# A four-layer transformer kernel: experts in pairs, POOL-weighted biases, moved early products, and small moves in the other stages

## The chip, the cores and the metric

The kernel runs on one core of a Trainium2 chip. The metric is the device time of one execution in microseconds, as the median of a few runs; lower is better. Engines are named as in the profile: PE (TensorE), DVE (VectorE), ACT (ScalarE), POOL (GpSimd), SP (SyncE).

## The reference, cut to what matters

Input x is 32 samples of 128 tokens by 144 features, with a condition vector per sample. Four layers follow each other: a rotation of a 64-dimensional subspace; an attention over heads with an MLP; the same with an RMS norm and normed queries and keys; an attention with a mixture of four experts. In code, for what the change touches:

```python
# layer 0
U, _ = qr(P)                       # 144 x 64
A = skew(silu(cond) @ W.T + b)     # 64 x 64 for each sample
R = expm(A)
x = x + ((x @ U) @ R - x @ U) @ U.T
# layer 1 attends among the 16 heads of each token
attn = softmax(einsum('nthd,ntkd->nthk', q * scale, k))
out = einsum('nthk,ntkd->nthd', attn, v)
# layer 3: each token takes the best two of four experts
logits = xf @ w_gate
gates = softmax(top_k(logits, 2)); cw = gates at their experts, 0 elsewhere
hmid = gelu(einsum('tc,ech->eth', xf, w1) + b1)       # 144 -> 576 for each expert
eo = einsum('eth,ehc->etc', hmid, w2) + b2            # 576 -> 144
x = x + g_mlp * einsum('te,etc->tc', cw, eo)
```

The kernel computes all four experts for all tokens and weights them by cw.

## The kernel before, in words

Each stage is a block of its own, with one program for each engine; semaphores order them. Inside a stage a step function is called for each sample (attention) or group of four samples (MLP, experts), and each call issues work of several samples at different depths. An engine's order is the order in which the step function is written.

**First block (lines 228 to 638).** A loop over i from 0 to 65 runs an elimination (the Gram matrix am) and, two behind it, a second one (hm), each step a chain PE, DVE, ACT, PE. Its matmuls are on lines 488, 491 and 497. Beside it, PE works off the matrix exponentials of 32 matrices in 22 units of eight parts (`part`, line 431), three or four parts a step from i = 14 (`FIRST`, `parts`); ACT copies each unit out (`unit`), POOL adds (line 282). The function `early` holds the early products: at i = 4 and 5 the skew matrices from the condition (lines 444, 445), at 7 and 8 the modulation vectors (454, 455), at 11 their transposes. For each of four groups of 32 PSUM partitions it issues the product with 128 rows and then that with 17 rows, which holds the bias. SP sends the skew matrices through memory to get them in another layout, and loads x and the weights when the early products are done, since x and the weights reuse their space. ACT makes the high parts of the split weights at i = 40 to 53 (`copy_at`, line 391); POOL makes the low parts of a whole layer at once, behind the loop (313, 314). Nine groups of four transposes of x (`turned`, 515) stand behind the loop, each copied out by ACT (402). Last come ACT's tanh on the gates (403), two transfers of the gates (255, 256), and a barrier.

**Rotation (lines 641 to 735)** and **stage h, the attention of layer 1 (lines 754 to 953)**. In stage h, DVE does most of it: products of q and k (895), their sum (906), the maximum (912), the subtraction (899), ACT the exponential into `prob` (842), POOL the product with v (862), PE the sum over keys by 16 matmuls with the identity (813), DVE the sum of the exponentials (909), its reciprocal (915) and the scaling (921). DVE also scales and shifts normalized x after the transpose (902, 903). An output goes through memory and back to be laid out anew (877, 879).

**Attention of layers 2 and 3 (`attention`)** and **MLP of layers 1 and 2 (`mlp`)**. In the attention DVE copies the transposed q pieces out (1299); PE reuses the bank for k (1098). In layer 2 three small steps on the sum of squares stand ahead of that copy (1290, 1294, 1296), and ACT's exponential (1201) and POOL's Newton steps (1245 to 1257) follow from them. In `mlp`, PE makes the first layer of a group in five tiles of 128, 128, 128, 128 and 64 hidden columns (`fc1`, 1422 to 1425: four matmuls of 512 columns each, since weights and inputs are split into high and low parts), into four banks in turn; ACT applies GELU (1510); then the transposes for a later group (1446, 1450); then the second layer (`fc2`, 1435: for each of four samples five matmuls of 144 columns, the fifth of 65 rows, which are the last 64 hidden columns and a row of ones for the bias).

**Experts (`mlp(2)`)**. The same for four experts a group. PE's order is fc1(0), fc1(1), logits (1458, 1459), fc2(0), fc1(2), transposes, fc2(1), fc1(3), fc2(2), fc2(3). DVE weights each expert's result by the gate while it adds it up (`take`, 1576 and 1580), in two banks for all experts, then multiplies by the modulation gate (1654) and adds to x (1656). POOL only makes the low parts of the input (1529, 1532). The routing weights take twelve small steps on DVE and an exponential on ACT (1496).

## Time and profile before

| | us |
|---|---|
| median of 3 runs | 1724.35 (1721.11 to 1727.78) |
| the profiled execution | 1725.25 |
| its span in the profile | 1723.5 |
| PE busy | 1416.8 (82%) |
| DVE busy | 1132.0 (66%) |
| ACT busy | 746.9 (43%) |
| POOL busy | 624.4 (36%) |

The span is what lies between the first and the last instruction of the profile; the execution's own time is 1.75 us more. The busy shares are means over eight stages. In the rows further down, "L1435" is line 1435 of the kernel; "out<-in" are names of tiles; "128*128 128x144" is the shape of the weights in PE (rows times columns) and of the moving data; an f32 matmul leaves two records, and each of `fc1`'s leaves one. What stands in brackets or behind a bar is the idle time of the engine before the instruction and what ended it. PEclk is the clock that was granted to PE, 1.00 being 2.4 GHz and 0.50 being 1.2 GHz.

### The profile page before, as it was taken

What the parts mean: (1) busy time and instruction counts of PE and PEld (TensorE: products, weight loads), DVE (VectorE), ACT (ScalarE), POOL (GpSimd) and SP (SyncE); (2) the same over time, 40 slices, a digit from 0 to 9 for tenths busy, and PEclk for the clock granted to TensorE, in tenths of its full rate; (3) what the DMA queues carried; (4) which work ended last, traced back from release to release, by engine and by line L of the source; (5) the groups of instructions that cost most, each with busy time, mean ns of one, the idle gap of its engine ahead of it and who ended that gap; (6) DMA issues with size and microseconds to landing.
All of it is one profiled execution on the core that took longest, in us unless ns stands there. A gap on an engine that the chain in (4) does not pass through costs nothing. (4 is left out here: it accounts for less than half of the span.)

```text
span 1723.5 us, 38066 instructions
## 1 busy us (share of the span) xinstructions
PE 1416.8 (82%) x13241; PEld 1114.6 (65%) x13241; DVE 1132.0 (66%) x3366; ACT 746.9 (43%) x1703; POOL 624.4 (36%) x953
## 2 busy tenths in 40 slices
PE   6888668787884983788888589499999699999998
PEld 1266437676663772566666477367777588888887
DVE  2378489999995675788888655678887533333321
ACT  1136311111111322787888333289998333333332
POOL 0042525555553232777776132234444200000000
PEclk9989778999997996799999799699999899999999
DMA  2330111111112001000000100100000000000000
GB/s 94 110 132 2 52 62 16 16 17 15 17 17 67 1 0 55 2 2 0 0 0 2 56 1 0 56 2 1 0 0 2 1 8 8 8 5 2 8 8 14
DMA packets 85838, 37.08 MB, mean 22 GB/s; under 512 B 70028, under 2 KB 82896, under 8 KB 84437
## 3 DMA queue, kind: packets, MB, share of 16 engines
q1 hardware_dynamic: 85014, 33.22, 7.4%
q10 hardware_dynamic: 720, 2.50, 0.4%
q8 instruction: 63, 1.03, 0.2%
q14 instruction: 41, 0.34, 0.1%
HBM read 30.35 MB, written 5.35 MB: 21 GB/s over the span
## 5 line engine op out<-in xcount | busy, mean ns | idle before, releaser
L1510 ACT ACTIVATE m_hid<-bank 128x512 f32<-128x512 f32 (+1 forms) x240 | 141.0, 597 | 285.8 <-PE bank L1425 285.6
L1435 PE MATMUL bank<-w_main,m_hid 128*128 128x144 f32 x1536 | 232.1, 296 | 9.0 <-DVE m_upd L1580 6.3
L1435 PEld LDWEIGHTS bank<-w_main,m_hid 128*128 128x128 f32 x1536 | 211.6, 197 | 14.2 <-ACT m_hid L1510 4.6
L862 POOL TENSOR_TENSOR h_pv_prod<-h_prob,h_v 128x2304 f32<-128x2304 f32 x32 | 146.0, 4562 | 124.3 <-ACT h_prob L842 123.8
L1529 POOL TENSOR_TENSOR m_lo<-m_h,m_hi 128x512 fp32r<-128x512 f32 x24 | 31.1, 1297 | 403.6 <-ACT m_hi L1492 403.6
L1284 DVE TENSOR_REDUCE a_rmax<-bank 128x8 f32<-128x1024 f32 x128 | 156.3, 1221 | 28.9 <-PE bank L1058 26.5
L813 PE MATMUL bank<-h_pv_prod,ident 128*128 128x144 f32 x1024 | 147.4, 308 | 2.9 <-POOL h_pv_prod L862 2.9
L813 PEld LDWEIGHTS bank<-h_pv_prod,ident 128*128 128x128 f32 x1024 | 144.7, 211 | 4.5 <-POOL h_pv_prod L862 3.4
L1580 DVE SCALAR_TENSOR_TENSOR m_upd<-bank,m_wts,m_upd 128x144 f32<-128x144 f32 x96 | 30.8, 363 | 175.1 <-PE bank L1435 175.1
L1164 ACT ACTIVATE a_pt<-bank 128x512 f32<-128x512 f32 x256 | 136.1, 579 | 8.3 <-PE bank L1069 8.3
L1422 PE MATMUL bank<-m_hi,w_hi 128*128 128x512 f32 (+1 forms) x240 | 100.0, 417 | 0.0
L1423 PE MATMUL bank<-m_hi,w_lo 128*128 128x512 f32 (+1 forms) x240 | 96.4, 402 | 0.0
L1425 PE MATMUL bank<-m_hi,w_st 128*128 128x512 f32 (+1 forms) x240 | 96.2, 401 | 0.0
L1424 PE MATMUL bank<-m_lo,w_hi 128*128 128x512 f32 (+1 forms) x240 | 96.0, 400 | 0.0
L1265 POOL TENSOR_TENSOR a_stack<-a_rest,a_stack 128x144 bf16<-128x144 f32 x128 | 58.1, 477 | 100.5 <-ACT a_stack L1215 100.0
L1066 PE MATMUL bank<-a_qs,a_ks 54*128 54x128 bf16 x1024 | 77.1, 224 | 9.5 <-ACT a_pt L1164 9.4
L895 DVE TENSOR_TENSOR h_qk_prod<-h_qk 128x2304 f32<-128x2304 f32 x32 | 81.7, 2553 | 4.6 <-ACT h_qk L847 4.6
L1204 ACT COPY a_ks<-bank 128x1024 bf16<-128x1024 bf16 x64 | 64.8, 1012 | 45.4 <-PE bank L1098 45.4
L906 DVE TENSOR_REDUCE h_score<-h_qk_prod 128x256 f32<-128x2304 f32 x32 | 81.0, 2530 | 0.0
L1435 PE MATMUL bank<-w_last,m_hid 65*128 65x144 f32 x384 | 80.7, 292 | 0.0
L1069 PE MATMUL bank<-a_neg_t,a_pick 64*128 64x128 bf16 x1024 | 76.3, 222 | 0.0
L1090 PE MATMUL bank<-a_pt,a_va 128*32 128x128 f32 x2048 | 69.7, 277 | 6.6 <-ACT a_pt L1164 6.6
(359 smaller groups left out, 3530.4 us busy)
## 6 DMA issues: line engine op xcount, KB each, us to landing
gate_all<-gates_dram SPq DMA_DIRECT2D x6, 2304.0 KB, 8.7
x_all<-in_x SPq DMA_DIRECT2D x1, 2304.0 KB, 9.9
turned<-h_out SPq DMA_DIRECT2D x32, 72.0 KB, 5.7
h_y<-turned SPq DMA_DIRECT2D x32, 72.0 KB, 1.8
out<-x_all SPq DMA_DIRECT2D x8, 288.0 KB, 2.4
gate_all<-in_skew SPq DMA_DIRECT2D x1, 2048.0 KB
gate_all<-in_split SPq DMA_DIRECT2D x1, 1368.0 KB
gate_all<-in_stack SPq DMA_DIRECT2D x1, 1368.0 KB
```

The source lines that it names most:

```text
L813: mm = nc.tensor.matmul(b_sum[w][:, 0:D], ident[:, :], pv_prod[:, w, k, :, :].rearrange("p h d -> p (h d)"), start=(k == 0), stop=(k == H ...
L862: nc.gpsimd.tensor_tensor(pv_prod[:, u, :, :, :], prob[:, u, :, :].rearrange("p h k -> p k h").unsqueeze(3).to_broadcast([P, H, H, DH]), v ...
L895: nc.vector.tensor_tensor(qk_prod[:, :, :, :], heads[:, 0].unsqueeze(2).to_broadcast([P, H, H, DH]), heads[:, 1].unsqueeze(1).to_broadcast ...
L906: nc.vector.tensor_reduce(score[:, w, :, :], qk_prod[:, :, :, :], AX.X, ALU.add).then_inc(S["score_done"], 1)
L1164: nc.scalar.activation(pt[:, w, 8 * half + c:8 * half + 8:2, :], b_st[c][:, :].rearrange("p (h t) -> p h t", t=T), ACT.Exp, scale=SM).then ...
L1284: nc.vector.tensor_reduce(rmax[:, 8 * half:8 * half + 8].rearrange("p (j c) -> p c j", c=2), s_pair, AX.X, ALU.max).then_inc(S["max_done"], 1)
L1422: nc.tensor.matmul(dst, w_hi[l][:, c], hi[:, u, 0, :], start=True, stop=False)
L1423: nc.tensor.matmul(dst, w_lo[l][:, c], hi[:, u, 0, :], start=False, stop=False)
L1424: nc.tensor.matmul(dst, w_hi[l][:, c], lo[:, u, :], start=False, stop=False)
L1425: nc.tensor.matmul(dst, w_st[l][:, c], hi[:, u, 1, :], start=False, stop=True).then_inc(S["fc1_mm"], 1)
L1435: mm = nc.tensor.matmul(b_fc2[s // 2][:, (s % 2) * D:(s % 2 + 1) * D], hid[0:k, e % 2 if experts > 1 else u, m, s * T:(s + 1) * T], wt, st ...
L1510: nc.scalar.activation(hid[0:width(m), e % 2 if experts > 1 else u, m, :], bank_of(u, e, m)[0:width(m), :], gelu).then_inc(S["gelu_done"], 1)
```

## The change

**Experts.** A function `experts` takes the place of `mlp(2)`. The last 64 hidden columns of experts 0 and 1 (and of 2 and 3) share one tile of 128 columns, so a pair has nine tiles. In the second layer the two halves of that tile are multiplied as two matmuls of 64 rows (rows 0 to 63 and 64 to 127 of PE) into two banks. The first layer has two banks in turn where it had four; the second layer has four where it had two, one for each expert of a pair and half of a group. The second layer of the second pair runs in the next step. The row of ones and the bias row are gone: POOL multiplies the four bias vectors by the routing weights and adds them (seven instructions a group), and DVE's first sum starts from that.

**First block.** The early products move to i = 9, 10, 12, 13 and 15, and run over the groups of 32 partitions inside, over the 128 and 17 rows outside. The exponentials start at i = 20, with four parts in each step. The transposes of x and their copies move into the loop (every third step from i = 36, one bank). POOL makes the low parts of the weights in fourteen pieces, between its additions. The split weights of layer 3 are loaded in ten transfers in place of two, to bring the pairs' columns together.

**Stage h.** ACT writes the exponential as a tenth element beside nine products, so the 16 matmuls also sum it (160 columns in place of 144), and DVE takes the reciprocal from PSUM. DVE weighs 4 of 16 keys, POOL 12. The scale-and-shift moves from DVE to ACT. Mean and variance are written for two samples at once.

**Attention of layer 2, MLPs.** The copy of the q pieces moves ahead of the small steps. The transposes of `mlp` move behind the second layer; its variances are computed for four samples at once.

```diff
-                FIRST = 14
+                FIRST = 20
...
-                    for _ in range(4 if i % 2 else 3):
+                    for _ in range(4):
...
+                turn_at = {36 + 3 * g: g for g in range(9)}
...
+                        def low_part(n):
+                            l, which, cols = copied[n]
+                            high = (w_hi, w_st)[which][l][:, cols]
+                            pool.wait_ge(hi_done, n + 1)
+                            nc.gpsimd.tensor_tensor((w_lo, w_st)[which][l][:, cols], w_raw[l][:, which, cols], high, ALU.subtract).then_inc(lo_done, 1)
...
                         for k in range(DOUBLINGS - 1):
+                            if k == 1:
+                                pool.wait_ge(x_in, 16)
+                                nc.gpsimd.tensor_copy(x_tail[:, :, :], x_all[:, :, P:D]).then_inc(xtail_done, 1)
                             for h in range(2):
                                 pool.wait_ge(unit_ev, 9 + 2 * k + h)
                                 cos = sc_of[(k + 1) % 2][:, :, 1, :]
                                 add(cos, cos, i2[:, :], h, True).then_inc(unit_add, 1)
+                                if k:
+                                    low_part(2 * (k - 1) + h)
...
-                        for l in range(L):
-                            pool.wait_ge(hi_done, sum(2 * len(copied[m]) for m in range(l + 1)))
-                            nc.gpsimd.tensor_tensor(w_lo[l][:, :], w_raw[l][:, 0, :], w_hi[l][:, :], ALU.subtract).then_inc(lo_done, 1)
-                            nc.gpsimd.tensor_tensor(w_st[l][:, :], w_raw[l][:, 1, :], w_st[l][:, :], ALU.subtract).then_inc(lo_done, 1)
...
-                            if i in (4, 5):
-                                if i == 4:
+                            if i in (9, 10):
+                                x = i - 9
+                                if i == 9:
                                     pe.wait_ge(sc_done, 2)
                                     pe.wait_ge(skew_in, 32)
-                                for n in range(4):
-                                    cols = slice((4 * (i - 4) + n) * 512, (4 * (i - 4) + n + 1) * 512)
-                                    dst = pair45[n * B:(n + 1) * B, (i - 4) * 512:(i - 3) * 512]
-                                    nc.tensor.matmul(dst, sc0[:, :], sk0[:, cols], start=True, stop=False)
-                                    mm = nc.tensor.matmul(dst, sc1[:, :], sk1[:, cols], start=False, stop=True)
+                                for k, (sc, sk) in enumerate(((sc0, sk0), (sc1, sk1))):
+                                    for n in range(4):
+                                        cols = slice((4 * x + n) * 512, (4 * x + n + 1) * 512)
+                                        mm = nc.tensor.matmul(pair45[n * B:(n + 1) * B, x * 512:(x + 1) * 512], sc[:, :], sk[:, cols], start=k == 0, stop=k == 1)
                                 mm.then_inc(raw_mm, 1)
...
+                            if i in turn_at:
+                                untangle(turn_at[i])
...
+            def weigh(eng, u, k):
+                n = k.stop - k.start
+                return eng.tensor_tensor(pv_prod[:, u, k, :, 0:DH], pv_prod[:, u, k, :, DH].unsqueeze(3).to_broadcast([P, n, H, DH]),
+                                         vv[:, u, k.start * DH:k.stop * DH].rearrange("p (k d) -> p k d", d=DH).unsqueeze(2).to_broadcast([P, n, H, DH]), ALU.mult)
...
+                                if k == POOL_KEYS:
+                                    pe.wait_ge(S["pv_rest"], b)
+                                mm = nc.tensor.matmul(b_sum[w][:, 0:H * (DH + 1)], ident[:, :], pv_prod[:, w, k, :, :].rearrange("p h d -> p (h d)"), start=(k == 0), stop=(k == H - 1))
...
                                 act.wait_ge(S["pv_done"], b + 1)
+                                act.wait_ge(S["pv_rest"], b + 1)
                             nc.scalar.copy(vv[:, u, :], b_mm[:, 2 * D:3 * D]).then_inc(S["v_copied"], 1)
...
+                        if has(b, -1):
+                            dve.wait_ge(S["exp_done"], b)
+                            weigh(nc.vector, w, slice(POOL_KEYS, H)).then_inc(S["pv_rest"], 1)
...
-                            if second:
+                            if second and experts > 1:
                                 transposes()
...
                             if products:
                                 fc2(experts - 1)
+                            if second and experts == 1:
+                                transposes()
...
+                b_fc1 = [bank[2], bank[3]]
+                b_fc2 = [[bank[4], bank[5]], [bank[6], bank[7]]]
...
+                            def fc1(p):
+                                for j in (TILES - 1, *range(TILES - 1)):
+                                    i = p * TILES + (j + 1) % TILES
+                                    if not isinstance(n, int) or n or i >= 2:
+                                        pe.wait_ge(S["set"], 1)
+                                        pe.wait_ge(S["gelu_done"], n * 2 * TILES + i - 1)
+                                    dst = b_fc1[i % 2][:, :]
...
+                            def fc2(f, p):
+                                pe.wait_ge(S["gelu_done"], (f + 1) * TILES)
+                                for half in range(2):
+                                    if not isinstance(f, int) or f:
+                                        pe.wait_ge(S["upd_done"], f * 4 + 2 * half - 2)
+                                    for s in (2 * half, 2 * half + 1):
+                                        dst = [b_fc2[half][e][:, (s % 2) * D:(s % 2 + 1) * D] for e in range(2)]
+                                        for e in range(2):
+                                            r = slice(64 * e, 64 * (e + 1))
+                                            nc.tensor.matmul(dst[e], hid[r, p, TILES - 1, s * T:(s + 1) * T], w_pair[r, p, :], start=True, stop=False)
+                                        for e in range(2):
+                                            for m in range(MT - 1):
+                                                o = off2 + ((2 * p + e) * 4 + m) * D
+                                                mm = nc.tensor.matmul(dst[e], hid[:, p, e * (MT - 1) + m, s * T:(s + 1) * T], w_main[l][:, o:o + D], start=False, stop=m == MT - 2)
...
+                            if products:
+                                pe.wait_ge(S["lo_done"], 2 * n + 2)
+                                fc1(0)
+                            if late:
+                                fc2(2 * n - 1, 1)
+                            if products:
+                                fc1(1)
+                            if front:
...
+                            if products:
+                                fc2(2 * n, 0)
...
+                                for e in range(E):
+                                    to = term[:, :, :] if e else bias[:, w, :, :]
+                                    if e > 1:
+                                        pool.wait_ge(S["bias_sum"], (n + 1) * (E - 1) + e - 1)
+                                    nc.gpsimd.tensor_tensor(to, b2[:, e, :].unsqueeze(1).to_broadcast([P, G, D]), wts[:, w, :, e:e + 1].to_broadcast([P, G, D]), ALU.mult).then_inc(S["bias_term"], 1)
+                                    if e:
+                                        pool.wait_ge(S["bias_term"], (n + 1) * E + e + 1)
+                                        nc.gpsimd.tensor_tensor(bias[:, w, :, :], bias[:, w, :, :], term[:, :, :], ALU.add).then_inc(S["bias_sum"], 1)
```

Between PE's `if front:` and the last `if products:` stand the logits and then the transposes. ACT applies GELU to all eighteen tiles of a group and then makes the high part of the next input and the routing exponential.

## Rows read from the trace of the kernel before

**Rows 1.** Windows by stage: us, busy us (instructions) of each engine, granted PE clock, DMA share, GB/s.

```profile
0.00:208.60 208.60, 159.73 (x1209) 90.27 (x1209) 117.53 (x608) 69.93 (x212) 57.66 (x49) 0.92 0.21 70
...
237.90:547.70 309.80, 235.61 (x1408) 193.79 (x1408) 272.49 (x514) 46.87 (x160) 164.11 (x64) 0.89 0.14 15
...
670.00:970.00 300.00, 238.34 (x3616) 178.69 (x3616) 238.16 (x642) 227.64 (x545) 202.73 (x544) 0.90 0.03 9
...
1353.40:1723.50 370.10, 352.04 (x2112) 312.36 (x2112) 118.67 (x374) 121.39 (x191) 21.23 (x16) 0.94 0.02 7
```

**Rows 2.** Timeline of weight loads, 12 to 90 us: start us, us, instructions [idle before].

```profile
21.21 0.18 PEld L444 LDWEIGHTS bank<-gate_all,sc 128*32 128x32 f32 x2 [8.24 <-issue]
...
35.95 0.29 PEld L488 LDWEIGHTS bank<-am,ident 64*64 64x64 f32 x2 [1.66 <-issue]
...
74.12 0.28 PEld L488 LDWEIGHTS bank<-am,ident 64*64 64x64 f32 x2 [1.40 <-issue]
...
75.46 0.28 PEld L488 LDWEIGHTS bank<-am,ident 64*64 64x64 f32 x2 [0.62 <-DVE am L589]
...
77.47 0.28 PEld L488 LDWEIGHTS bank<-am,ident 64*64 64x64 f32 x2 [0.61 <-DVE am L589]
```

**Rows 3.** Timeline of all engines, 180 to 245 us, end of the first block.

```profile
201.07 5.97 POOL L314 TENSOR_TENSOR w_st<-gate_all,w_st 128x2736 fp32r<-128x2736 f32 x1
...
203.64 0.49 SPq L256 DMA_DIRECT2D gates_dram<-gts  x1
208.60 9.14 SPq L113 DMA_DIRECT2D gate_all<-gates_dram  x2
```

**Rows 4.** Timeline of DVE, 370 to 388 us, stage h.

```profile
372.93 2.55 DVE L895 TENSOR_TENSOR h_qk_prod<-h_qk 128x2304 f32<-128x2304 f32 x1
...
381.53 2.55 DVE L895 TENSOR_TENSOR h_qk_prod<-h_qk 128x2304 f32<-128x2304 f32 x1
384.00 0.42 DVE L899 TENSOR_TENSOR h_score<-h_score,h_top 128x256 f32<-128x256 f32 x1
384.34 0.41 DVE L902 TENSOR_SCALAR h_ht<-bank,mod 128x128 f32<-128x128 f32 x1
384.66 0.39 DVE L903 TENSOR_SCALAR h_ht<-bank,modt 16x128 f32<-16x128 f32 x1
```

**Rows 5.** Waits, 700 to 980 us: us in total, times, longest us.

```profile
PE bank L1098 <- DVE a_qs L1299: 28.2, 28, 1.5
```

**Rows 6.** Timeline of PE, 596 to 622 us, first MLP.

```profile
604.09 0.65 PE L1446 MATMUL bank<-ident,m_hn 128*128 128x128 f32 x4 [1.72 <-DVE m_hn_st L1603]
```

**Rows 7.** Timeline of PE, 1422 to 1468 us, experts.

```profile
1452.94 1.25 PE L1435 MATMUL bank<-w_main,m_hid 128*128 128x144 f32 x8 [0.74 <-DVE m_upd L1580]
...
1457.87 0.48 PE L1422 MATMUL bank<-m_hi,w_hi 128*128 128x512 f32 x1
...
1462.38 0.40 PE L1425 MATMUL bank<-m_hi,w_st 128*64 128x512 f32 x1
1462.62 0.39 PE L1422 MATMUL bank<-m_hi,w_hi 128*128 128x512 f32 x1
...
1467.27 0.28 PE L1458 MATMUL bank<-w_main,m_h 128*128 128x4 f32 x2
```

**Rows 8.** Timeline of PE, 760 to 771 us, attention.

```profile
761.27 1.08 PE L1090 MATMUL bank<-a_pt,a_va 128*32 128x128 f32 x32
```

**Rows 9.** Timeline of ACT, 1422 to 1468 us, experts.

```profile
1462.82 0.59 ACT L1510 ACTIVATE m_hid<-bank 64x512 f32<-64x512 f32 x1 [0.33 <-PE bank L1425]
```

**Rows 10.** Timeline of all engines, 180 to 245 us, rotation.

```profile
217.20 0.76 PE L689 MATMUL bank<-bm,zt 64*128 64x144 f32 x8
...
217.89 0.65 PE L671 MATMUL bank<-xt_main,u 128*64 128x256 f32 x4
```

**Rows 11.** Windows, the stretch behind the logits of one group.

```profile
1425.40:1429.50 4.10, 4.10 (x21) 4.10 (x21) 2.02 (x12) 0.22 (x1) 0.00 (x0) 0.58 0.00 0
```

**Rows 12.** The page's groups: busy us, mean ns of one | idle before.

```profile
L1529 POOL TENSOR_TENSOR m_lo<-m_h,m_hi 128x512 fp32r<-128x512 f32 x24 | 31.1, 1297 | 403.6 <-ACT m_hi L1492 403.6
```

More of the change, by code:

```diff
@@ L398, in _ @@
                         nc.scalar.copy(ct[:, 1, :], ct[:, 0, :]).then_inc(corr, 1)
-                        for g in range(9):
-                            act.wait_ge(xt_mm, g + 1)
-                            src = bank[4 + g % 4][:, :].rearrange("p (s c) -> p s c", c=T)
-                            nc.scalar.copy(xt_main[:, 4 * g:4 * g + 4, :] if g < 8 else xt_tail[:, :, :], src).then_inc(xt_ev, 1)
                         nc.scalar.activation(gts[2 * B:P, 0, :], gts[2 * B:P, 0, :], ACT.Tanh).then_inc(gate_ev, 1)
@@ L468, in early, with turned @@
                                     mm.then_inc(modt_mm, 1)
+                        def turned(g):
+                            if g == 0:
+                                pe.wait_ge(x_in, 16)
+                            if g:
+                                pe.wait_ge(xt_ev, g)
+                            if g == 8:
+                                pe.wait_ge(xtail_done, 1)
+                            for s in range(4):
+                                src = x_all[:, 4 * g + s, 0:P] if g < 8 else x_tail[:, 8 * s:8 * s + 8, :].rearrange("p b f -> p (b f)")
+                                mm = nc.tensor.transpose(bank[1][:, s * T:(s + 1) * T], src, ident[:, :])
+                            mm.then_inc(xt_mm, 1)
                         pe.wait_ge(pt_in, 32)
```

388 lines of the change are left out of this document (295 added, 93 removed).

## The prediction

> **What bounds the kernel now.** I read the windows by stage first [rows 1]. There is no single bound. The first block (Gram-Schmidt loop and matrix exponentials) takes 208.6 us with no engine full; stage h, the first attention, keeps DVE busy for 272.5 of 309.8 us; the second attention (670 to 970 us) fills nothing; in the experts PE works 352.0 of 370.1 us. So each stage is costed by itself, and the seven differences are added.
>
> Then the timelines. In the first block the loop stands still while PE makes the early products: eight matmuls of 512 columns begin at 21.21 us and end at 35.95, and with the second eight and the twelve of 432 columns the stretch ends at 74.12 [rows 2]. At full rate a loop step takes 77.47 - 75.46 = 2.0 us [rows 2]. The weight of 21.21 us is idle for 8.24 us ahead of it: the skew matrices arrive then. The block's end is a tail: POOL subtracts weights from 201.07 to 207.04 us, and the next block starts at 208.60, although the last gate transfer was issued at 203.64 [rows 3]. In stage h one batch takes 381.53 - 372.93 = 8.60 us on DVE [rows 4]. In the second attention PE waits for the copy of the q pieces, 28.2 us in 28 waits [rows 5]; in the MLPs for normalized x, 1.72 us in a group [rows 6]. In the experts a tile of the first layer takes (1467.27 - 1462.62)/5 = 0.93 us, the 64 wide one as long as the others, and a second layer of one expert (20 matmuls) 1457.87 - 1452.94 = 4.93 us, 0.246 each; the last expert's waits 0.74 us for DVE [rows 7].
>
> **The change part by part**, against the profiled execution's 1725.25 us (span 1723.5; 0.9 over the median 1724.35).
>
> *Early products.* They move from steps 4, 5, 7, 8 to 9, 10, 12, 13, and four matmuls with one moving row range but different groups of 32 output columns now follow each other. First, five more steps run ahead: 5 x 2.0 = 10 us, so they start at about 23.2 us, behind the data's arrival. Second, overlap. Before, each alternates 128 and 17 rows and nothing overlaps: 14.74/8 = 1.84 us a matmul [rows 2]. The nearest row for the new order is L1090, the same form (128*32) on rotating column groups: 16 matmuls (32 records) of 128 columns in 1.08 us, 0.068 each [rows 8], where one alone at the experts' rate would take 0.246 x 128/144 = 0.22: 3.2 at a time. The products cost 2 x 14.74 + 12 x 1.84 x 432/512 = 48 us now; at 3.2 at a time (1.7 in the step that has two groups) 17 us. Gain 31 + 10 - 2 for the later start = 39 us. Bounds: no overlap, 8; all at the 2 x higher clock as well, 47. I take 39, since the row is of the same form.
>
> *Transposes of x and low weights into the loop.* POOL's tail and ACT's table load behind nine copies leave the end; the end is then DVE's u1, the tanh and the gate transfer. The tanh moves some 7 us forward, so the next block starts near 200.6: gain 8 (4 if the transfer is later than I think, 9 at most: POOL's overhang plus its wait). In return nine times four transposes (0.65 us, [rows 6]) and a copy sit inside loop steps, and POOL's fourteen pieces share its time with the exponentials; half of it shows: +4 (0 to 10). Four parts a step instead of 3.5 finish at the same step.
>
> *Stage h*, per batch on DVE: gone are two scale-and-shifts (L902, L903: 0.32 each from start to start) and the sum over keys, 256 elements as L899 has them, 0.34; half of the statistics' tail goes too, an estimate of 0.15. New is 4/16 of the weighing, 576 elements at L895's rate, 2.55 x 576/2304 = 0.64, and an estimated 0.1 because the reciprocal now feeds the next instruction [rows 4]. Net 0.39 x 32 = 12 us. PE's sums grow from 144 to 160 columns, in a stage where it is busy 235.6 of 309.8 us [rows 1]; ACT takes the two scale-and-shifts and is busy 46.9. Its value copy now waits for DVE's part too, in the next step, ahead of the two output copies: I cost that at nothing because PE needs these only behind its sums; uncovered it would be the 0.64 of that part, each batch. Range -16 to +10.
>
> *Second attention.* The q copy goes ahead of the three small steps of the q/k norm. PE's 28.2 us go, but those steps feed ACT's exponential and POOL's long chain, and POOL is busy 202.7 of 300 [rows 1]; that chain gets 0.6 us later and takes most back. 5 us (-2 to 11).
>
> *MLPs.* Transposes behind the second layer, so the wait of 1.72 goes; but the second layer now follows its last GELU directly: 0.44 to ACT's start and 0.59 of work [rows 7, 9], less the 0.23 that the matmul itself streams: 0.8 exposed. The 0.9 that is left shows in some four groups of each MLP: 7 us (-1 to 12), with nothing for the merged variances, which lie beside PE's work.
>
> *Experts*, per group of four, on PE:
> - First layer 18 tiles in place of 20: 1.87.
> - Second layer: 64 full matmuls plus 8 pairs of 64 rows, in place of 80. L689 is the form (64*128, 144 columns, two row halves): two pairs in 217.89 - 217.20 = 0.69, 0.345 a pair, its switches included [rows 10]. 8 x (2 x 0.246 - 0.345) = 1.2. Bounds: as one matmul, 0.246: 2.0; one after the other with switches: -1.
> - The 0.74 wait goes: between two second layers there is now a first layer.
> - New: only two banks for the first layer. A tile's last matmul starts 0.70 into the tile; ACT starts 0.44 later and takes 0.59: 1.73 of the 1.86 until the bank is due again. So nearly covered; with the table load at a group's start and the logits' copy (the second transposes now come right behind it) 0.5 a group. Upper bound 0.2 a tile, 3.6.
> - Clock: behind the logits the granted clock was 0.58 over 4.1 us [rows 11], partly the 1.2 GHz level. The logits stay, so this stays.
> - Biases: seven POOL instructions, 1.297 x 576/512 = 1.46 each [rows 12], 10 us a group, needed a group later; POOL is busy 21.2 of 370 us [rows 1]. Nothing, unless they hold DVE up.
>
> 1.87 + 1.2 + 0.74 - 0.5 = 3.3; eight groups 26.5, and the memset of the hidden tile at the start 0.9: 27 us (5 to 40).
>
> Sum: 39 + 8 - 4 + 12 + 5 + 7 + 27 = 94. 1725.25 - 94 = 1631; against the median 1630.
>
> **The Trainium skill.** Page "TensorEngine Tiling (Array Packing)", Key Properties, says that different tiles work in parallel but that changing the tiling mode drains TensorE. By the first half the trace agrees (L1090 and L689 above). The second half speaks against eight pairs between full matmuls: sixteen mode changes a group, and it is the fourth case below.
>
> **The rivals.**
> 1. As summed, each term near its value: 1630. Chance 0.62.
> 2. The early products don't overlap at 512 columns (the one row for it has 128, and its data lie otherwise): 31 less, 1661. Chance 0.12. Against it: same form, same order.
> 3. The two banks bind: ACT's turnaround shows in each tile, 0.2 x 144 = 29 us, 1659. For it: only 0.13 us of slack. Chance 0.11.
> 4. The pairs don't pay: 64 pairs at 0.49 plus a switch of 0.05 (an estimate) either side, instead of 0.345, +16 us, 1646. That is what the page's rule gives, its price bounded by the rows. Against it: L689's 0.345 already has a switch per pair of pairs. Chance 0.08.
> 5. **Slower.** The short waits of the two-bank first layer bring PE's clock to its 1.2 GHz level in the experts' steady state. The place is the loop over groups; eight groups hold about 8 x (16.8 + 18.5) = 282 us of matmuls at full clock, and at the lower one each takes twice as long (a stretch at the lower one is in [rows 11]), so up to 1912. It decides from 94 us of matmuls at half clock on, a third of them. Against it: the trace's stage has a clock of 0.94 with waits of 0.74. Chance 0.03.
>
> The skill's page "TensorE: Matmul & The Clock Gate", A second HAM failure mode, describes that swing for kernels that cycle through PSUM banks; here the clock fell only behind the logits so far.
>
> 6. The moves are hidden: front transposes and h gain nothing, ACT reloads a table for the new scale-and-shifts, everything else holds: 1650 to 1680. Chance 0.04.
>
> **How the numbers follow.** The forecast is case 1, 1630. Its own terms spread by some 20 us either way (1608 to 1655). To hold 8 in 10 the range also takes cases 2 to 4, and reaches a little below: 1602 to 1667. About 0.5%, 9 us, can be told from no change; every case but 5 ends faster than that: faster 0.96, same 0.01, slower 0.03.
>
> **What would show it.** Early products at steps 9 to 13: blocks of about 4.5 us instead of 14.74, and the next block starting near 165 us instead of 208.6. Stage h: 8.2 us from one L895 to the next. Second attention: no PE wait for the q copy, a later POOL chain. MLPs: a wait for the last GELU of about 0.8. Experts: 41 us a group, 9 tiles of 0.93 to 0.95, pairs of 0.35, a granted clock that dips only behind the logits. I would be wrong if the early products still take 1.8 us each, if tiles of the first layer are over 1.1 us apart, or if DVE's instructions stretch while POOL weighs biases.

## The result, and the profile after

The changed kernel takes 1641.94 us (median of 4 runs, 1640.81 to 1642.66), the kernel before 1725.84 in the same comparison: ratio 0.9517, 95% interval 0.9495 to 0.9539. The forecast was 1630, so the direction and most of the size held, and 11 us of the sum of 94 did not come.

The windows of the changed kernel by stage, cut where each stage's first memset starts, the first block where the next one issues its first transfer (columns as in [rows 1]):

```profile
core 0: us, PE busy (x) PEld busy (x) DVE busy (x) ACT busy (x) POOL busy (x), PEclk, DMA share, GB/s
0.00:157.10 157.10, 121.93 (x1209) 86.00 (x1209) 112.86 (x608) 70.72 (x212) 58.66 (x57) 0.94 0.29 95
157.10:191.90 34.80, 26.83 (x200) 16.32 (x200) 20.10 (x100) 6.58 (x20) 8.10 (x8) 0.79 0.38 137
191.90:456.40 264.50, 214.38 (x1283) 177.71 (x1284) 249.70 (x373) 67.26 (x208) 113.48 (x43) 0.96 0.15 16
...
489.50:599.40 109.90, 88.91 (x544) 76.44 (x544) 74.97 (x242) 32.79 (x49) 28.32 (x24) 0.92 0.06 22
599.40:902.00 302.60, 236.62 (x3616) 174.23 (x3616) 246.26 (x656) 230.55 (x545) 200.79 (x544) 0.91 0.03 9
...
1011.90:1281.10 269.20, 230.00 (x3616) 171.46 (x3616) 211.03 (x555) 210.46 (x481) 112.94 (x224) 0.92 0.03 10
1281.10:1640.40 359.30, 344.31 (x2048) 282.75 (x2048) 121.00 (x373) 114.05 (x175) 90.94 (x72) 0.96 0.02 7
```

With the same marks in the trace of before (208.6, 547.0, 661.2, 971.0, 1084.6, 1353.4, 1723.5), the 83.1 us between the two spans divide so:

| stage | before | after | measured | forecast |
|---|---|---|---|---|
| first block | 208.6 | 157.1 | -51.5 | -43 (39 + 8 - 4) |
| rotation and stage h | 338.4 | 332.4 | -6.0 | -12 |
| first and second MLP | 114.2 + 113.6 | 109.9 + 109.9 | -8.0 | -7 |
| second attention | 309.8 | 302.6 | -7.2 | -5 |
| third attention | 268.8 | 269.2 | +0.4 | 0 |
| experts | 370.1 | 359.3 | -10.8 | -27 |

**First block.** PE's timeline shows the early products: sixteen records (eight matmuls) in 3.7 us, where [rows 2] had 14.74. The last line is the first of the products in the trace of before, with the idle time of PE ahead of it.

```profile
23.28 3.79 PE L473 MATMUL bank<-gate_all,sc 128*32 128x512 f32 x16
...
27.83 3.79 PE L473 MATMUL bank<-gate_all,sc 128*32 128x512 f32 x16
...
34.39 1.67 PE L482 MATMUL bank<-x_all,sc 128*32 128x432 f32 x8
...
38.40 1.65 PE L482 MATMUL bank<-x_all,sc 128*32 128x432 f32 x4
```
```profile
21.24 1.89 PE L444 MATMUL bank<-gate_all,sc 128*32 128x512 f32 x2 [8.08 <-DMA gate_all<-in_skew]
```

The rows of 432 columns are the first half of each step: the one with only two column groups (x4) takes as long as the one with four (x8). In either kernel a single product of 512 columns takes 1.84 us, about twice what 512 columns take at the experts' rate (0.246 x 512/144 = 0.87), although PEclk reads 1.00 in these stretches; why is open. The products now take 13.8 us of PE and no longer 48.4, 34.6 less. The wait of 8.1 us for the skew matrices is gone as well, since their data are there when step 9 is reached. Together that is 42.7, and the loop's own marks show the same: ACT's square roots ahead of the first product and behind the last, five steps apart, lie at 12.19 and 74.75 us before and at 22.41 and 42.19 now, 42.8 less. The last square root of the loop comes 39.3 earlier (142.80 for 182.10), so from there on the loop pays some 3.5 us for the transposes, POOL's pieces and ACT's transfers that now lie inside. The tail, from the last square root to the next block, took 26.5 us and takes 14.3:

```profile
153.41 0.32 ACT L431 ACTIVATE gts<-gts 64x144 f32<-64x144 f32 x1
...
154.13 0.49 SPq L269 DMA_DIRECT2D gates_dram<-gts  x1
157.12 0.33 SPq L115 DMA_DIRECT2D gate_all<-gates_dram  x1
```

ACT's tanh, which followed the nine copies of x, starts at 153.41, POOL's last work starts at 147.56, and the next block starts 3.0 us behind the issue of the last gate transfer; it was 5.0, under POOL's overhang [rows 3].

**Stage h.** One step of DVE, and the end of the next one, which has the statistics of two batches (start us, us, engine, line):

```profile
316.31 0.75 DVE L807 TENSOR_TENSOR h_pv_prod<-h_pv_prod,h_v 128x576 f32<-128x576 f32 x1
316.98 2.55 DVE L934 TENSOR_TENSOR h_qk_prod<-h_qk 128x2304 f32<-128x2304 f32 x1
...
319.78 2.55 DVE L941 TENSOR_REDUCE h_score<-h_qk_prod 128x256 f32<-128x2304 f32 x1
322.36 0.42 DVE L944 TENSOR_REDUCE h_top<-h_score 128x16 f32<-128x256 f32 x1
322.70 0.25 DVE L948 RECIPROCAL h_rsum<-bank 128x16 f32<-128x16 f32 x1
323.05 0.31 DVE L952 TENSOR_TENSOR h_out<-bank,h_rsum 128x144 f32<-128x144 f32 x1
...
324.14 0.35 DVE L924 TENSOR_SCALAR h_hn<-x_all,mean_all,rstd_all 128x144 f32 x1
...
325.30 2.55 DVE L934 TENSOR_TENSOR h_qk_prod<-h_qk 128x2304 f32<-128x2304 f32 x1
...
332.54 0.17 DVE L966 COPY mean_all<-aggr 128x2 f32 x1
...
333.19 0.35 DVE L924 TENSOR_SCALAR h_hn<-x_all,mean_all,rstd_all 128x144 f32 x1 [0.36 <-issue]
...
334.35 2.55 DVE L934 TENSOR_TENSOR h_qk_prod<-h_qk 128x2304 f32<-128x2304 f32 x1
```

From one L934 to the next it is 8.32 without the statistics and 9.05 with them. The trace of before alternates too, 8.60 and 9.17 to 9.21, which the forecast's single period of 8.60 had missed; the mean fell from 8.89 to 8.68.

**Experts.** PE in one group, and the first layer of a late one:

```profile
1423.72 0.52 PE L1793 MATMUL bank<-w_pair,m_hid 64*128 64x144 f32 x4
1424.16 2.23 PE L1797 MATMUL bank<-w_main,m_hid 128*128 128x144 f32 x16
1426.32 0.52 PE L1793 MATMUL bank<-w_pair,m_hid 64*128 64x144 f32 x4
```
```profile
1560.22 0.49 PE L1779 MATMUL bank<-m_hi,w_hi 128*128 128x512 f32 x1
...
1561.24 0.40 PE L1779 MATMUL bank<-m_hi,w_hi 128*128 128x512 f32 x1
...
1562.24 0.48 PE L1779 MATMUL bank<-m_hi,w_hi 128*128 128x512 f32 x1
...
1563.27 0.39 PE L1779 MATMUL bank<-m_hi,w_hi 128*128 128x512 f32 x1
```

A sample of two experts (a pair of 64-row matmuls, four records, then eight full ones, sixteen) takes 1426.32 - 1423.72 = 2.60 us. The full ones at [rows 7]'s 0.246 are 1.97 of it, so the pair costs 0.63, not the forecast 0.345 and not even two matmuls' 0.49. The tiles start 1.02, 1.00 and 1.03 us apart there, against 0.93; in the loop's middle most are 0.93 to 0.96 apart, and those behind ACT's table load at a group's start (1.28 us, at 1453.93) up to 1.28. Adding PE's time by block over the stage: 144 tiles of the first layer take 147.6 us, 1.025 each (160 took 152.7), the second layer with its transposes 174.4 (181.1 before).

### The profile page after: what moved, and what is told of

It is laid out like the page before. It is cut to its first block and busy times, and to the rows that moved or that the text cites. A ratio compares the mean times of both kernels' runs of the same rounds, so it can differ in the third digit from the quotient of the medians.

```text
span 1640.4 us, 37835 instructions
## 1 busy us (share of the span) xinstructions
PE 1370.2 (84%) x13177; PEld 1077.3 (66%) x13177; DVE 1119.8 (68%) x3181; ACT 768.6 (47%) x1751; POOL 651.2 (40%) x1001
## 3 DMA queue, kind: packets, MB, share of 16 engines
q8 instruction: 63, 1.03, 0.3%
## 5 line engine op out<-in xcount | busy, mean ns | idle before, releaser
L807 POOL TENSOR_TENSOR h_pv_prod<-h_pv_prod,h_v 128x1728 f32<-128x1728 f32 x32 | 111.4, 3480 | 158.1 <-ACT h_pv_prod L874 158.1
L843 PE MATMUL bank<-h_pv_prod,ident 128*128 128x160 f32 x1024 | 151.6, 308 | 2.4 <-POOL h_pv_prod L807 2.4
L1797 PE MATMUL bank<-w_main,m_hid 128*128 128x144 f32 x1024 | 146.8, 298 | 0.0
L1843 ACT ACTIVATE m_hid<-bank 128x512 f32<-128x512 f32 x144 | 85.5, 598 | 124.7 <-PE bank L1782 124.6
L1797 PEld LDWEIGHTS bank<-w_main,m_hid 128*128 128x128 f32 x1024 | 132.9, 195 | 9.7 <-issue 0.8
L1545 ACT ACTIVATE m_hid<-bank 128x512 f32<-128x512 f32 (+1 forms) x80 | 47.7, 597 | 110.6 <-PE bank L1458 110.5
L934 DVE TENSOR_TENSOR h_qk_prod<-h_qk 128x2304 f32<-128x2304 f32 x32 | 81.7, 2552 | 5.2 <-ACT h_qk L885 5.2
L1468 PE MATMUL bank<-w_main,m_hid 128*128 128x144 f32 x512 | 74.9, 289 | 10.9 <-ACT m_hid L1545 10.9
L1468 PEld LDWEIGHTS bank<-w_main,m_hid 128*128 128x128 f32 x512 | 66.8, 189 | 18.6 <-ACT m_hid L1545 18.6
L1779 PE MATMUL bank<-m_hi,w_hi 128*128 128x512 f32 x144 | 62.5, 434 | 4.3 <-ACT m_hid L1843 4.3
```

What stands on the lines that cost most here:

```text
L807: return eng.tensor_tensor(pv_prod[:, u, k, :, 0:DH], pv_prod[:, u, k, :, DH].unsqueeze(3).to_broadcast([P, n, H, DH]), vv[:, u, k.start * ...
L843: mm = nc.tensor.matmul(b_sum[w][:, 0:H * (DH + 1)], ident[:, :], pv_prod[:, w, k, :, :].rearrange("p h d -> p (h d)"), start=(k == 0), st ...
L934: nc.vector.tensor_tensor(qk_prod[:, :, :, :], heads[:, 0].unsqueeze(2).to_broadcast([P, H, H, DH]), heads[:, 1].unsqueeze(1).to_broadcast ...
L1468: mm = nc.tensor.matmul(b_fc2[s // 2][:, (s % 2) * D:(s % 2 + 1) * D], hid[0:k, e % 2 if experts > 1 else u, m, s * T:(s + 1) * T], wt, st ...
L1779: nc.tensor.matmul(dst, tile_columns(w_hi[l], p, j), hi[:, u, 0, :], start=True, stop=False)
L1797: mm = nc.tensor.matmul(dst[e], hid[:, p, e * (MT - 1) + m, s * T:(s + 1) * T], w_main[l][:, o:o + D], start=False, stop=m == MT - 2)
```

## The experiments

Twelve kernels were run, each timed in three rounds against the kernel before, which took 1723.2 to 1723.9. Eleven are edits of the changed kernel (1641.94), one is an edit of the kernel before. "Faster" and "slower" are differences of medians to the changed kernel, unless said otherwise. It was timed in another comparison, in which the kernel before took 1725.84; by the ratios the differences come out some 1 to 3 us lower for a gain and higher for a loss. Effects of that size are therefore read from the profiles.

**The pair as full matmuls.**

```diff
-r = slice(64 * e, 64 * (e + 1))
-nc.tensor.matmul(dst[e], hid[r, p, TILES - 1, ...], w_pair[r, p, :], ...)
+nc.tensor.matmul(dst[e], hid[:, p, TILES - 1, ...], w_pair[:, p, e, :], ...)
```

w_pair has a copy for each expert, with zeros in the other expert's 64 rows.

> Edit of the changed kernel: the shared tile's second layer as two full 128-row matmuls a sample, against weights whose other 64 rows are zero, instead of the pair of 64-row matmuls. Theory A (changing between 64-row and 128-row matmuls is what makes the pair dear: a sample takes 2.60 us in the changed kernel's trace, of which 8 full matmuls at 0.246 make 1.97 and the pair 0.63): a sample takes 10 x 0.246 = 2.46, so 64 x 0.14 = 9 us faster than the changed kernel, about 1633. Rival B (the pair itself costs the forecast 0.345 and the full ones became slower for another reason): 64 x (0.49 - 0.345) = 9 us slower, about 1651.

Measured 1632.09 us (1631.34 to 1633.10), ratio 0.9471 (0.9446 to 0.9495): 9.9 faster. PE's timeline:

```profile
1423.35 0.65 PE L1794 MATMUL bank<-w_pair,m_hid 128*128 128x144 f32 x4
1423.84 2.12 PE L1798 MATMUL bank<-w_main,m_hid 128*128 128x144 f32 x16
1425.80 0.65 PE L1794 MATMUL bank<-w_pair,m_hid 128*128 128x144 f32 x4
```

A sample takes 2.45 us, ten times 0.245. Theory A holds.

**The pair torn apart.**

```diff
 for e in range(2):
     nc.tensor.matmul(dst[e], hid[r, p, TILES - 1, ...], w_pair[r, p, :], ...)
-for e in range(2):
     for m in range(MT - 1): ...
```

> Edit of the changed kernel: the two 64-row matmuls of a sample are no longer neighbours; each is followed by its own expert's four full ones, so that there are four changes between 64 and 128 rows a sample instead of two, and nothing for a half to run beside. Theory A (a pair is 0.246 of streaming and two changes of 0.19): 2 x (0.246 + 0.38) = 1.25 instead of 0.63, 64 x 0.62 = 40 us slower, about 1682. Rival B (the halves run one after the other anyway, 0.49, and both changes together cost 0.14): 64 x 0.14 = 9 us slower, about 1651.

Measured 1687.20 us (1685.06 to 1692.28), ratio 0.9785 (0.9758 to 0.9812): 45 slower than the changed kernel (A had 40). In the profiled execution, the slowest of its four, the granted clock also fell behind the logits in four groups, which is some 7 us more than in the changed kernel's trace.

```profile
1425.06 0.51 PE L1793 MATMUL bank<-w_pair,m_hid 64*128 64x144 f32 x2
1425.50 1.25 PE L1796 MATMUL bank<-w_main,m_hid 128*128 128x144 f32 x8
1426.67 0.51 PE L1793 MATMUL bank<-w_pair,m_hid 64*128 64x144 f32 x2
```

One half with its four full matmuls takes 1.61, and less 4 x 0.246 that is 0.63: a single 64-row matmul between full ones costs as much as the pair. So the two halves do run side by side, and what is dear is the change of rows, before and behind: (0.63 - 0.246)/2 = 0.19 each. The changed kernel's trace shows both: from the pair's start to that of the full ones it is 1424.16 - 1423.72 = 0.44 us, 0.246 and 0.19, and the full ones last 1426.32 - 1424.16 = 2.16 until the next pair starts, 1.97 and 0.19. The forecast's row fits too. L689's two pairs stand next to each other, with the 128-row L671 behind them: 2 x 0.246 + 0.19 = 0.68, where [rows 10] had 0.69. The forecast halved that, and so took half a change for each pair where the experts have two.

**Three banks for the first layer** (on top of the full rows).

```diff
-b_fc1 = [bank[2], bank[3]]
-b_fc2 = [[bank[4], bank[5]], [bank[6], bank[7]]]
+b_fc1 = [bank[2], bank[3], bank[4]]
+b_fc2 = [bank[5], bank[6], bank[7], bank[5]]
```

A bank of the second layer holds one sample, its two experts side by side; DVE takes sample by sample.

> On top of the full-row form: three banks rotate under the first layer of the experts instead of two; the second layer gives one bank up (each sample's two experts share a bank, DVE takes sample by sample). Theory A (two banks bind: the first layer's 144 tiles take 147.6 us, 1.025 each, against 0.933 at full rate): tiles at 0.93 to 0.95, so 9 to 12 us faster than the full-row form, about 1623. Rival B (the tiles are slow by the granted clock and by the stage's start, which another bank leaves alone): within 2 us of the full-row form. Rival C (DVE's finer steps, two dependent instructions a sample, now hold PE up): slower, PE waiting for DVE's sums.

Measured 1629.20 us (1628.09 to 1631.06), ratio 0.9455 (0.9430 to 0.9481): 2.9 faster than the full-row form.

```profile
1550.98 0.49 PE L1781 MATMUL bank<-m_hi,w_hi 128*128 128x512 f32 x1
...
1552.01 0.40 PE L1781 MATMUL bank<-m_hi,w_hi 128*128 128x512 f32 x1
...
1552.94 0.40 PE L1781 MATMUL bank<-m_hi,w_hi 128*128 128x512 f32 x1
...
1553.88 0.39 PE L1781 MATMUL bank<-m_hi,w_hi 128*128 128x512 f32 x1
```

This is the block that the changed kernel's lines of 1560.22 show. But for the first of a block (1.03) the tiles are 0.93 apart again, and the first layer takes 137.9 us, 0.96 a tile, instead of 146.0. That is theory A's mechanism and 8.1 of its 9 to 12 us. But the second layer with the transposes gave 4.4 back: behind the logits the matmuls fell to the lower clock in three groups ahead of the last ones (10.43, 11.20 and 10.77 instead of 9.71), where the full-row form had one (10.61).

**Transposes behind the second layer.** In step(), the block `if second:` with the transposes moves behind `fc2(2 * n, 0)`.

> Edit of the changed kernel: in the experts the transposes go behind the second layer instead of between the logits and it. In the kernel before, the second layer stood right behind the logits and took 6.59 us instead of 4.82 in all seven groups, at a lower granted clock; in the changed kernel, where the transposes stand between, the block is longer than its usual 10.23 in three groups of seven only (11.88, 10.87, 13.17). Theory A (the transposes behind the logits keep the clock from falling in most groups): without them the second layer takes 11.9 to 13 in all seven groups, 6 to 12 us slower than the changed kernel, about 1650. Rival B (in which groups the clock falls does not hang on that order): the same number of long blocks, within 3 us.

Measured 1635.73 us (1634.31 to 1638.11), ratio 0.9496 (0.9479 to 0.9512): 6.2 faster (3.6 by the ratios), where A said slower and B no change; in the profile the stage takes 353.7 instead of 359.3. Both were wrong. The second layer right behind the logits took 10.31 or 10.32 in all five groups up to the loop's end, with no dip at all, then 11.95 and 11.90 in the last two; the tile block behind the transposes took 8.65 instead of 9.09. (That the long blocks are the clock's doing is seen in the changed kernel's: from 1401 to 1404 us, in its block of 11.88, the granted clock is 0.50, the 1.2 GHz level.) So the clock can stay up behind the logits without the transposes. What keeps it up stays open; the kernel before dipped in all seven groups. Each count is of one traced execution, and executions of one kernel differ: this kernel's four had mean granted clocks from 0.929 to 0.936, the changed kernel's 0.930 to 0.932. How much of the difference between counts is the order's is therefore not shown.

**All keys on POOL, and fourteen.** POOL_KEYS in stage h is H - 4 = 12 in the changed kernel. First 16, DVE's part deleted, then 14.

> Edit of the changed kernel: in stage h POOL weighs all sixteen keys, DVE none. Theory A (DVE's own instructions set the period of stage h, and its share of the weighing, 0.67 us from start to start, buys nothing): 32 x 0.67 = 21 us faster, about 1621, POOL's instruction 4.6 instead of 3.5 us. Rival B (the chain exponential, POOL's weighing, PE's sums, DVE's reciprocal is as long as the period: with 1.1 us more on POOL, PE's sums come late and DVE waits at its reciprocal): between no gain and 15 us slower.

Measured 1645.18 us (1644.34 to 1647.60), ratio 0.9550 (0.9525 to 0.9576): 3.2 slower, though DVE lost 0.67 us of work a batch. The stage ends at 495.1 instead of 489.5, and 1.2 of that was there when the first block ended. Theory A fell: from one long product to the next it is 8.53 and 8.86 us by turns, together what 8.32 and 9.05 were, so something took back the 0.67. B's mechanism is there too: in the stage's steady part PE's sums kept DVE waiting 4.6 us in all (1.1 in the changed kernel), most of the 4.4 that are left of the growth. What ate A's 21 us is in the timeline of that kernel:

```profile
324.36 4.57 POOL L807 TENSOR_TENSOR h_pv_prod<-h_pv_prod,h_v 128x2304 f32<-128x2304 f32 x1 [3.09 <-ACT h_pv_prod L874]
...
327.80 1.23 DVE L923 TENSOR_SCALAR h_hn<-x_all,mean_all,rstd_all 128x144 f32 x1
...
332.96 4.58 POOL L807 TENSOR_TENSOR h_pv_prod<-h_pv_prod,h_v 128x2304 f32<-128x2304 f32 x1 [4.02 <-ACT h_pv_prod L874]
...
336.40 1.16 DVE L964 COPY mean_all<-aggr 128x2 f32 x1
...
337.55 0.34 DVE L923 TENSOR_SCALAR h_hn<-x_all,mean_all,rstd_all 128x144 f32 x1
```

POOL's instruction of 324.36 ends at 328.93; DVE's scale-and-shift (L923, the normalization) starts at 327.80 and ends at 329.03, 1.23 us for an instruction that takes 0.34 when POOL is idle. The copy of 336.40 (0.17 elsewhere) ends at 337.56, POOL's at 337.54. The stage's groups show the same as means: L923 0.83 here and 0.46 with twelve keys, L964 (in thirteen of its sixteen) 1.16 here and 0.17 with twelve.

> Edit of the changed kernel: in stage h POOL weighs fourteen keys, DVE two. Where POOL weighed all sixteen, DVE's small copies and scale-and-shifts that fell into POOL's instruction lasted until its end (1.16 and 1.23 us instead of 0.17 and 0.35), and stage h grew. Theory A (DVE has a stretch of about 3.5 us, from its long sum to the next normalization, in which POOL can weigh without holding it up, so twelve keys, 3.47 us, just fit): POOL's instruction of 4.0 us ends some 0.5 later, DVE's next instruction is held by as much, and its own share is 0.3 shorter: from 1 us faster to 6 us slower. Rival B (the hold-up comes only from weighing all sixteen, by something else): 32 x 0.3 = 10 us faster.

Measured 1638.78 us (1637.51 to 1640.32), ratio 0.9512 (0.9495 to 0.9529): 3.2 faster by the medians, 0.9 by the ratios; in the profile stage h ends at 484.8 instead of 489.5, 4.7 earlier, of which 0.6 come from the first block. 4.1 is beyond theory A's range and under half of B's, and the times alone would not tell it from none. POOL's instruction took 4.02; the same two DVE groups went to 0.64 and 0.61, which is the hold-up A describes, while DVE's own share fell from 0.75 to 0.45. An idle stretch ahead of L924, 4.4 us in all, went as well (0.8 left), which A had not counted.

**Early products in the old inner order.**

```diff
-for k, (sc, sk) in enumerate(((sc0, sk0), (sc1, sk1))):
-    for n in range(4):
+for n in range(4):
+    for k, (sc, sk) in enumerate(((sc0, sk0), (sc1, sk1))):
```

> Edit of the changed kernel: only the inner order of the early products goes back (128 and 17 rows alternate for each group of 32 output columns), their steps stay. Theory A (four matmuls on different column groups run side by side only where they follow each other): blocks of eight take 14.7 us instead of 3.7, the whole 28 products 48 instead of 13.8: 34 us slower, about 1676. Rival B (they overlap in either order, and what made them slow before was something of their old place): no difference.

Measured 1676.54 us (1676.37 to 1677.36), ratio 0.9723 (0.9696 to 0.9750): 34.6 slower, as A has it.

```profile
23.17 14.81 PE L473 MATMUL bank<-gate_all,sc 128*32 128x512 f32 x16
...
38.74 14.81 PE L473 MATMUL bank<-gate_all,sc 128*32 128x512 f32 x16
```

**The kernel before with the new inner order alone** (same edit the other way round, at the old steps).

> Edit of the kernel before: of the whole change only the inner order of the early products (first the 128-row matmuls of the four groups of 32 output columns, then the 17-row ones), at their old steps. Theory A (the order alone gives the overlap): products 13.8 us instead of 48.2, 34 us faster than the kernel before, about 1690; the steps' move and the rest give the other 50. Rival B (the new place, behind the data's arrival, is part of it): the first block waits for its data, under 30 us gained.

Measured 1692.16 us (1684.53 to 1694.50), ratio 0.9804 (0.9774 to 0.9834): 31.0 faster than the kernel before. The next block starts at 174.9 instead of 208.6, 33.7 earlier, so the first block gave theory A's 34, without the move of the steps; the wait of 8.1 us for the skew matrices is still in it. The 31 of the medians lies within the interval of that (0.6% wide, 10 us).

**MLPs with the transposes ahead of the second layer.** `if second and experts > 1:` becomes `if second:`, and the later call goes.

> Edit of the changed kernel: in the two plain MLPs the transposes go back ahead of the second layer. The two MLPs gained 7.5 us together. Theory A (the order is what gained, the merged variances nothing): 7 us slower, about 1649, the wait for normalized x of 1.7 us back in each group. Rival B (the merged variances on DVE are what gained, since normalized x comes earlier by them): under 3 us slower.

Measured 1650.52 us (1649.89 to 1650.69), ratio 0.9571 (0.9545 to 0.9598): 8.6 slower, as A has it. In the profiles 5.6 of it lie in the two MLPs (113.0 and 112.4 us), 1.3 in the attention between them. The waits of PE in the first MLP, of the changed kernel and then of this one:

```profile
PE bank L1479 <- DVE m_hn_st L1638: 14.0, 2, 7.2
PE bank L1468 <- ACT m_hid L1545: 5.4, 8, 0.7
```
```profile
PE bank L1479 <- DVE m_hn_st L1636: 21.4, 7, 7.2
PE bank L1468 <- ACT m_hid L1543: 1.4, 2, 0.7
```

**Second attention with the q copy at its old place.** The three lines of the copy (L1320 to L1322) go back behind the logarithm's copy.

> Edit of the changed kernel: in the second attention DVE's copy of the q pieces goes back behind the three small steps of the q/k norm. That stage gained 7.1 us. Theory A (the copy's place): 7 us slower, about 1649, PE waiting for the copy again (28 us in 28 waits) and a granted clock of 0.89 instead of 0.91 in the stage. Rival B (the gain is the clock's doing, by other work in the stage): within 2 us.

Measured 1648.87 us (1645.28 to 1652.23), ratio 0.9568 (0.9539 to 0.9597): 6.9 slower, as A has it; the stage itself is 5.1 longer (307.7) in the profiled execution, the fastest of the four (1645.28). PE's wait for the copy, and the one for POOL's stack, in the changed kernel and in this one:

```profile
PE bank L1113 <- POOL a_stack L1297: 16.7, 29, 3.3
...
PE bank L1130 <- DVE a_qs L1322: 3.6, 17, 0.8
```
```profile
PE bank L1130 <- DVE a_qs L1331: 30.0, 30, 1.6
...
PE bank L1113 <- POOL a_stack L1297: 5.5, 4, 3.3
```

**ACT's transfers one a step.**

```diff
-if i == 18:
+if 18 <= i < 28:
```

> Edit of the changed kernel: ACT issues its ten weight transfers one a loop step instead of all in one step. Theory A (the ten issues take 6.5 us of ACT in a row and PE waits 4.0 us for the norm behind them): 3 to 5 us faster, about 1638, since a step leaves ACT room for one issue. Rival B (each issue, 0.3 to 1.8 us, lengthens its own step, and the weights come later): no gain, up to 3 us slower.

Measured 1640.87 us (1640.09 to 1642.27), ratio 0.9516 (0.9489 to 0.9543): 1.1 faster, which the measurement does not tell from none. In the profile the wait of 4.0 us is gone and the loop ends at 141.63 instead of 142.80: 2.8 of the 4.0 came back in the steps that now hold an issue.

**The best parts together**: full rows, three banks, one transfer a step.

> Full 128-row matmuls for the shared tile, three banks for the experts' first layer, and ACT's weight transfers one a loop step, together. If their gains over the changed kernel add (1641.9 - 1629.2 = 12.7 for the first two, 1.1 for the transfers): 1628. If the transfers' 1.1 was noise: 1629.

Measured 1625.35 us (1623.91 to 1627.18), ratio 0.9430 (0.9412 to 0.9448). That is faster than the kernel before, and than the changed kernel by 16.6 us (15.0 by the ratios). It is 3 us below the sum of the gains, within the interval, so whether the transfers' 1.1 was noise stays open. Fourteen keys and the transposes behind the second layer, 3 and 6 us by themselves, were not tried with it.

## Why the prediction was right, and where its sum was off

*Early products* (39 forecast): right, shown by two runs. Four matmuls on different column groups run side by side at 512 columns as well. Measured were 48.4 - 13.8 = 34.6 for the 31, and 42.8 for the whole term, the other 8.1 being the wait for the skew matrices (10 - 2 = 8 forecast; the move was not run by itself). The overlap was mis-sized a little: all four at once, not 3.2.

*Transposes and low weights* (8 gained in the tail, 4 paid in the loop): 12.2 and 3.5. Part of what the tail gained beyond the forecast was on DVE: in the trace of before its L632 starts at 193.50 under a POOL subtraction that ends at 195.17, and takes 1.75 us; the same instruction (L655) takes 0.22 now.

```profile
193.50 1.75 DVE L632 SCALAR_TENSOR_TENSOR ct<-cw,ident 64x64 f32<-64x64 f32 x1
```

The 3.5 in the loop are the forecast's 4, but not all of them the transposes and pieces that it named: ACT's ten issues in one step, 6.5 us in a row, were a wait (PE 4.0 us behind L378) that it did not name, and spreading them gave 1.2 back. The kernel before had a wait of 2.8 at that place.

*Stage h* (12 forecast, 6.0 measured): the gone instructions were sized right (0.64 and 0.33). Three additions were not: the long sum is now followed by its own consumer (2.58 from start to start instead of 2.46), the reciprocal's delay was 0.19 more and not 0.1, and reading the wider sums costs 0.07. The statistics gave 0.30 a batch rather than 0.15. In all -0.97 - 0.30 + 0.67 + 0.12 + 0.19 + 0.07 = -0.22, 7 us for 32 batches.

*Second attention* (5 forecast, 7.2 measured), but not by the forecast's balance. POOL's later chain took back more than the copy gave: PE waits 16.7 us for POOL's stack where it had waited 5.8, and the usual period from one batch to the next went from 7.91 to some 8.09, with 8.50 in every fourth. What fell away are the long periods, 8.7 to 10.0 us from one L1290 to the next, of which the trace of before has seven in the stage's steady part; the granted clock in its last 230 us was 0.96, in the changed kernel's last 230 us of the stage 0.99. With the copy back, the long periods came back (9.52, 9.36, 9.43). That PE's waits for the copy are what let the clock fall is the reading of both; no run changed the clock by itself.

*MLPs* (7 forecast, 8.0 measured): right. The transposes' place gave 5.6 of it by the run that undid it; the other 2.4 were not undone (the merged variances, costed at nothing, may be in them). The wait for the last GELU is 5.4/8 = 0.68 (0.8 forecast).

*Experts* (27 forecast, 10.8 measured): here lies the miss, in three terms.
- The second layer's pair, forecast as a gain of 1.2 us a group. It is a loss of 8 x (0.63 - 0.49) = 1.1, a swing of 18 us over eight groups: the forecast's fourth case (chance 0.08, 16 us) with the right size but not its reason. It had the halves one after the other and a switch of 0.05; they run side by side, and a switch is 0.19. The first case's 0.345 had one switch for two pairs. The Trainium skill (page "TensorEngine Tiling (Array Packing)", Key Properties) says that a change of tiling mode drains TensorE. The trace agrees, with 0.19 us for each.
- Two banks, forecast at 0.5 us a group. First-layer tiles took 147.6 - 144 x 0.933 = 13.2 us over full rate, against 3.4 before: 9.8 us and not 4. ACT's turnaround of 1.73 against 1.86 covers most tiles of the loop's middle, which are 0.93 to 0.96 apart. The table load at a group's start, which the forecast named, and the late groups (up to 1.03) are where the rest lies; the third case (29 us) was a third true, and three banks took 8.1 of the 9.8 away.
- The clock behind the logits, forecast to stay. In the two traces it dipped in three groups of seven instead of all, some 6 us better. This, and waits of DVE's sums gone at 1.1 us a group rather than 0.74 (some 3 us), gave back about 9 of the 24 us of the other two misses.

Of the three signs of being wrong none came in the mean: the products are not at 1.8 us each, a tile of the first layer is 1.025, and DVE's weighted sums take 0.36 us in both kernels, beside POOL's biases too. That the total lies only 11 us off is in part luck: the first block gave 8.5 us more than forecast, the second attention and the MLPs 3 more, while the experts and stage h fell 22 short.

## What to carry to other kernels

Take the price of an operation from a row where its neighbours are the same as in the new place: two 64-row pairs next to each other, with one change behind them, cost 0.69 us, a single pair among full matmuls 0.63, and zero-padding it to full rows (0.49) was the faster form. Put matmuls that share a row range and differ in their 32-column group behind each other: 28 products of 432 and 512 columns went from 48 to 14 us by the order of two loops. When work moves between two engines, look at which of their instructions will then run at the same time, and not only at the sum of each.

## What the runs showed of the hardware that was not expected

While POOL runs a long tensor operation, some of DVE's instructions last until it ends: with sixteen keys on POOL a copy of two columns took 1.16 us instead of 0.17 and a scale-and-shift of 144 columns 1.23 instead of 0.34, both ending within 0.1 us of POOL's, while a sum, a maximum, a batch-norm statistic and operations that read PSUM ran beside it at their usual time. The Trainium skill (page "SBUF — State Buffer", "SBUF: two separate sides") says that DVE and POOL share one pair of ports, locked by whole instructions, for DVE's faster modes and its operations with two inputs in SBUF. The trace agrees in that the two were held until a whole instruction of POOL had ended; that they are of the faster modes is not shown. The runs with 12, 14 and 16 keys also show why the weighing fits only between DVE's long sum and its next normalization. Other cases of it have two inputs in SBUF: L632 in the kernel before (1.75 us instead of 0.22), and in the experts now the product L1942, 1.09 us under POOL's low part where the same step (L1617) took 0.22. The copy with one column in place of two (L745 in the kernel before) kept its 0.15 us under POOL.

A matmul of 64 rows and 144 columns between full ones costs 0.63 us whether or not another half runs beside it, 0.19 for each change.

The granted clock behind the experts' logits fell in seven of seven groups before, three of seven in the changed kernel, and in two, both behind the loop, when the transposes moved away; with full rows it was two, with three banks four. Each is the count of one execution, and no rule was found that fits all of them.
